# Channel mix in the block of retention and cross attention, and another order of work in a step of relative attention

## The diff under test

The layer functions of retention, cross attention and channel mix now give programs for one block; each is a generator that is advanced step by step. Channel mix loads at step 27 of cross attention, and its step -2 stands beside step 36 of cross attention (whose last step is 41). It takes its batches from HBM as soon as cross attention has stored each one, and uses banks that cross attention has given free: in its first batches one bank each for r and v, later two. Its tiles lie where retention's own were. In relative attention the turning of the second two probabilities moves to the end of TensorE's step and its copies to the start of the next; the first turning of the distances moves ahead of the values, and VectorE's copy of it ahead of the fourth bias addition.

```diff
-def channel_mix_layer(nc, mem, bank, ident_in, x_in, x_out, w, nb):
+def channel_mix_layer(nc, mem, bank, ident, before, x_out, w, nb):
...
     def turn_bank(b):
+        return bank[2 + b % 2]
+
+    def k_bank(b):
         return bank[b % 2]
+    def late(b):
+        return b >= 4 and b % 2 == 1
     def r_bank(b):
-        return bank[4 + b % 2]
+        return bank[4 if late(b) else 6]
     def v_bank(b):
-        return bank[6 + b % 2]
+        return bank[5 if late(b) else 7]
+    def same_bank(b):
+
+        return b - 2 if b >= 6 else b - 1 if 1 <= b <= 4 else None
+    def take_x(sp, b):
+        before["give_x"](sp, b, xin[:, b % XS], x_loaded[b % XS])
...
@@ relative attention, scalar @@
+                if (U := turn_of(s - 1)) is not None:
+                    keep_turned(U, 2)
                 if (U := turn_of(s)) is not None:
                     keep_turned(U, 0)
                 if (U := scores_of(s)) is not None:
                     exponentials(U, 0)
-                if (U := turn_of(s)) is not None:
-                    keep_turned(U, 2)
-                if (U := scores_of(s)) is not None:
                     exponentials(U, 1)
@@ relative attention, vector @@
+                if (U := turn_of(s - 1)) is not None:
+                    keep_turned(U, 3)
                 if (U := scores_of(s)) is not None:
                     add_bias(U, 0)
                 if (U := turn_of(s)) is not None:
                     keep_turned(U, 1)
                 if (U := scores_of(s)) is not None:
                     add_bias(U, 1)
+                    add_bias(U, 2)
+                if (U := dist_of(s)) is not None:
+                    dve.wait_ge(wT_mm, 2 * U + 1)
...
+                    dve.tensor_copy(wT[:, U % 2, 0].rearrange("p r s -> p (r s)"), bank[6][:]).then_inc(wT_dve, 1)
                 if (U := scores_of(s)) is not None:
-                    add_bias(U, 2)
                     add_bias(U, 3)
-                if (U := turn_of(s)) is not None:
-                    keep_turned(U, 3)
...
-                if (U := dist_of(s)) is not None:
-                    dve.wait_ge(wT_mm, 2 * U + 1)
...
@@ relative attention, tensor @@
                 if (U := turn_of(s)) is not None:
                     turn_probs(U, 0)
                     turn_probs(U, 1)
+                if (U := dist_of(s)) is not None:
+                    turn_dist(U, 0)
                 if (U := values_of(s)) is not None:
                     values(U)
-                if (U := turn_of(s)) is not None:
-                    turn_probs(U, 2)
-                    turn_probs(U, 3)
                 if (U := table_of(s)) is not None:
                     table(U, s)
...
                 if (U := dist_of(s)) is not None:
-                    turn_dist(U, 0)
                     turn_dist(U, 1)
...
+                if (U := turn_of(s)) is not None:
+                    turn_probs(U, 2)
+                    turn_probs(U, 3)
@@ the block @@
+def first_layers(nc, mem, bank, ident_in, x_in, x_mids, x_out, w_first, w_second, w_third, nb):
+
+    LOADS_2, OPEN_2, LOADS_3, OPEN_3 = 8, GROUPS * nb, 27, GROUPS * nb + 3
+    LAST_2 = GROUPS * nb + 9
...
+    def chained(name, engine):
+        steps_2, steps_3 = second[name](engine), third[name](engine)
...
+        for s in range(5, LAST_2 + 1):
+            next(steps_2)
+            if s == (LOADS_3 if name == "sync" else OPEN_3) or s > OPEN_3:
+                next(steps_3)
+        for steps in (steps_2, steps_3):
+            for _ in steps:
+                pass
```

More of the change, by code:

```diff
@@ L142, in normalise, with retention_layer @@
                               ALU.subtract, ALU.mult) for t in range(TT)]
-def retention_layer(nc, mem, bank, ident_in, x_in, x_out, w, nb):
+def retention_layer(nc, mem, bank, ident, room, ident_in, x_in, x_out, w, nb):
     def sb(name, shape, dt=F32):
@@ L677, in retention_layer, with cross_attention_layer @@
     programs = dict(sync=sync, gpsimd=gpsimd, scalar=scalar, vector=vector, tensor=tensor)
-    return programs, dict(ident=ident, room=room, last=UNITS + 9, end_of=end_of, take_x=take_x, scores_read=scores_read,
+    return programs, dict(end_of=end_of, take_x=take_x, scores_read=scores_read,
                           far_taken=far_taken, sums_taken=sums_taken, chunks_taken=chunks_taken,
                           results_taken=results_taken)
-def cross_attention_layer(nc, mem, bank, before, x_out, w, nb):
+def cross_attention_layer(nc, mem, bank, ident, room, before, x_out, w, nb):
     def sb(name, shape, dt=F32):
@@ L808, in sync @@
             yield
-        for k in range(2):
-            sp.wait_ge(stored[k], 16 * (nb // 2))
     def gpsimd(pool):
@@ L1088, in cross_attention_layer, with give_x, ring_taken, work_taken @@
     programs = dict(sync=sync, gpsimd=gpsimd, scalar=scalar, vector=vector, tensor=tensor)
-    return programs, dict(take_x=take_x, held=XS)
-def channel_mix_layer(nc, mem, bank, ident_in, x_in, x_out, w, nb):
+    def give_x(sp, b, to, done):
+        sp.wait_ge(stored[b % 2], 16 * (b // 2 + 1))
+        sp.dma_start(to, batch_of(x_out, b)).then_inc(done, 16)
+    def ring_taken(engine, units):
+        engine.wait_ge(probs_ready, 4 * units)
+    def work_taken(engine):
+        engine.wait_ge(x_used, nb)
+    def sums_taken(engine):
+        engine.wait_ge(oU_ready, UNITS)
+    return programs, dict(take_x=take_x, held=XS, give_x=give_x, ring_taken=ring_taken, work_taken=work_taken,
+                          sums_taken=sums_taken)
+def channel_mix_layer(nc, mem, bank, ident, before, x_out, w, nb):
     XS = 4
+    UNITS = GROUPS * nb
     def sb(name, shape, dt=F32):
@@ L1106, in channel_mix_layer @@
     xin, shifted = sb("xin", [XS, TT, D]), sb("shifted", [2, DC, SEQ + 1])
-    before, mixed = sb("before", [2, 2, DC, SEQ]), sb("mixed", [2, 2, DC, SEQ])
+    rest, mixed = sb("rest", [2, 2, DC, SEQ]), sb("mixed", [2, 2, DC, SEQ])
     r, relu_k, k_act = sb("r", [2, TT, D]), sb("relu_k", [2, DC, SEQ]), sb("k_act", [2, DC, SEQ])
@@ L1110, in channel_mix_layer @@
     st, mv, ve, rs = sb("st", [TT, 6]), sb("mv", [2, TT, 2]), sb("ve", [2, 2]), sb("rs", [2, 2])
-    ident_loaded, mu_loaded, weights_loaded, consts = (sem("ident_loaded"), sem("mu_loaded"), sem("weights_loaded"),
-                                                       sem("consts"))
+    mu_loaded, weights_loaded, consts = sem("mu_loaded"), sem("weights_loaded"), sem("consts")
     x_loaded, stored = [sem(f"x_loaded{k}") for k in range(XS)], [sem(f"stored{u}") for u in range(2)]
-    turned, xT_ready, before_ready, mixed_ready = (sem("turned"), sem("xT_ready"), sem("before_ready"),
+    turned, xT_ready, rest_ready, mixed_ready = (sem("turned"), sem("xT_ready"), sem("rest_ready"),
                                                    sem("mixed_ready"))
@@ L1127, in turn_bank @@
     def turn_bank(b):
+        return bank[2 + b % 2]
+    def k_bank(b):
         return bank[b % 2]
-    def k_bank(b):
-        return bank[2 + b % 2]
+    def late(b):
+        return b >= 4 and b % 2 == 1
     def r_bank(b):
-        return bank[4 + b % 2]
+        return bank[4 if late(b) else 6]
     def v_bank(b):
-        return bank[6 + b % 2]
[L1139 to L1167, removed]
@@ new lines, in v_bank, with sync @@
+        return bank[5 if late(b) else 7]
[3 more added lines that the diff above has]
+        before["give_x"](sp, b, xin[:, b % XS], x_loaded[b % XS])
+    def sync(sp):
+        for b in range(2):
+            take_x(sp, b)
+        sp.dma_start(mu[:], w["mu"]).then_inc(mu_loaded, 16)
+        weights = load_all(sp, weights_loaded, [(wk[:], w["wk"]), (wr[:], w["wr"]), (wv[:], w["wv"])])
+        for b in range(2, XS):
+            take_x(sp, b)
+        yield
+        for s in STEPS:
+            if (b := batch(s - 1)) is not None:
+                if b + XS < nb:
+                    sp.wait_ge(x_used, b + 1)
+                    take_x(sp, b + XS)
+                sp.wait_ge(y_ready, b + 1)
+                sp.dma_start(batch_of(x_out, b), yout[:, b % 2]).then_inc(stored[b % 2], 16)
+            yield
+        sp.wait_ge(weights_loaded, weights)
+        for u in range(2):
+            sp.wait_ge(stored[u], 16 * (nb // 2))
@@ L1168, in _, with gpsimd @@
+    def gpsimd(pool):
+        pool.wait_ge(x_loaded[0], 16)
+        pool.memset(shifted[:, :, :, 0:1], 0.0)
+        pool.memset(half[:], -0.5)
+        pool.drain()
+        pool.wait_ge(mu_loaded, 16)
+        pool.tensor_scalar(mu_rest[:], mu[:], -1.0, 1.0, ALU.mult, ALU.add).then_inc(consts, 1)
+        yield
+        for s in STEPS:
+            if (b := batch(s - 1)) is not None:
                 pool.wait_ge(var, b + 1)
                 pool.tensor_tensor(rs[:, b % 2], ve[:, b % 2], half[:], ALU.pow).then_inc(rstd, 1)
-        @block.scalar
@@ L1172, in _ @@
[L1172 to L1252, removed]
-                    turn(pe, tiles(turn_bank(b)), xin[:, b % XS], ident).then_inc(turned, 1)
```

(160 more changed lines are left out.)

9 lines of the change are left out of this document (3 added, 6 removed).

## What the kernel has to compute

```python
x = _layernorm(x + retention(x, ...))
x = _layernorm(x + cross_attention(x, ctx_1024, ctx_1024, ...))
x = _layernorm(x + channel_mix(x, ...))
x = _layernorm(x + relative_attention(x, ...))
x = _layernorm(x + mlstm(x, ctx_1024, ctx_1024, ...))
x = _layernorm(x + peer(x, ...))

# channel_mix
x_prev = concatenate([zeros((B, 1, C)), x[:, :-1, :]], axis=1)
xr = mu_r * x + (1.0 - mu_r) * x_prev
xk = mu_k * x + (1.0 - mu_k) * x_prev
r = sigmoid(einsum('btc,dc->btd', xr, W_r))
k_act = square(relu(einsum('btc,dc->btd', xk, W_k)))
out = r * einsum('btc,dc->btd', k_act, W_v)

# relative_attention: 16 heads of 16, distances clipped to -64..64
score = einsum('bhqd,bhkd->bhqk', q, k) + einsum('bhqd,qkd->bhqk', q, rel_emb_k[dist])
attn = softmax(score, axis=-1)
ctx = einsum('bhqk,bhkd->bhqd', attn, v) + einsum('bhqk,qkd->bhqd', attn, rel_emb_v[dist])
out = ctx @ W_out + b_out
```

## Where the time went without the edit

| what | before |
|---|---|
| median of three runs (lowest, highest) | 1909.27 us (1908.36, 1912.04) |
| profiled execution, its own time / its span | 1910.99 / 1909.2 us |
| TensorE busy, VectorE busy, ScalarE busy | 85%, 63%, 35% |
| last matmul of cross attention ends, first of mix starts | 590.6, 601.1 us |
| last matmul of mix ends, first of relative attention starts | 654.9, 665.5 us |
| mix, 616 to 636 us: TensorE, VectorE, ScalarE busy | 20.0, 18.7, 11.1 us |
| relative attention, 740 to 800 us: TensorE, VectorE, ScalarE busy | 51.2, 32.7, 32.2 us |
| the same: share of the DMA engines' time, rate | 0.86, 307 GB/s |
| relative attention, 740 to 1040 us: TensorE idle before the score matmuls | 20.7 us |

### Its profile

The page is one execution under the profiler, slowest core; times in us unless marked ns, Lnnn a source line. Parts: engine busy times, 40 slices in busy tenths (PEclk is TensorE's granted clock), DMA queues, the critical chain, the costliest instruction groups (busy, mean ns, idle before and its releaser), DMA issues. The chain is left out here.

```text
span 1909.2 us, 38543 instructions
## 1 busy us (share of the span) xinstructions
PE 1625.7 (85%) x14742; PEld 1272.6 (67%) x14742; DVE 1209.3 (63%) x3881; ACT 671.8 (35%) x1408; POOL 272.1 (14%) x240
## 2 busy tenths in 40 slices
PE   5799987899985778888888758489799999999998
PEld 4577766656654656666666547367678878878876
DVE  2555564455543835565665527835989888888894
ACT  3333232256553345555555423104222222222210
POOL 1444435100000110000000003400100100000010
PEclk9899998999997988999999976689899999999999
DMA  3100000001001278888888550062000000000000
GB/s 120 45 18 18 18 17 12 17 18 35 15 17 57 86 264 314 302 296 314 293 304 287 186 145 12 28 255 89 2 2 13 9 6 13 7 7 13 2 7 12
DMA packets 96613, 175.39 MB, mean 92 GB/s; under 512 B 16048, under 2 KB 80944, under 8 KB 91696
## 3 DMA queue, kind: packets, MB, share of 16 engines
q1 hardware_dynamic: 96432, 172.92, 26.0%
HBM read 93.07 MB, written 79.69 MB: 90 GB/s over the span
## 5 line engine op out<-in xcount | busy, mean ns | idle before, releaser
L104 PE MATMUL bank<-per_xT,per_down 128*128 128x256 f32 x1024 | 250.6, 390 | 2.3 <-ACT per_xT L2352 1.6
L2655 PE MATMUL bank<-per_up,per_act_w 128*128 128x256 f32 x1024 | 242.4, 382 | 0.0
L2655 PEld LDWEIGHTS bank<-per_up,per_act_w 128*128 128x128 f32 x1024 | 195.5, 192 | 27.0
L104 PEld LDWEIGHTS bank<-per_xT,per_down 128*128 128x128 f32 x1024 | 190.4, 192 | 29.9 <-issue 2.7
L2359 ACT ACTIVATE per_act_w<-bank 128x512 f32<-128x512 f32 x128 | 76.2, 597 | 364.2 <-PE bank L104 329.6
L1545 DVE CUSTOM_DVE_ANT_0 rel_summed<-bank,rel_bias 128x256 f32<-128x256 f32 x256 | 93.0, 421 | 60.2 <-PE bank L1659 47.0
L1460 ACT ACTIVATE rel_probs<-rel_summed,rel_low 128x256 f32<-128x256 f32 x256 | 114.1, 519 | 7.9 <-DVE rel_low L1545 7.8
L104 PE MATMUL bank<-ret_x2T,ret_w_in 128*128 128x256 f32 x384 | 96.9, 411 | 16.4 <-DVE ret_x2T L449 16.4
L910 DVE TENSOR_REDUCE xat_mx<-bank 128x2 f32<-128x512 f32 x128 | 79.5, 684 | 33.0 <-PE bank L958 32.9
L104 PEld LDWEIGHTS bank<-ret_x2T,ret_w_in 128*128 128x128 f32 x384 | 77.5, 207 | 30.8 <-DVE ret_x2T L449 11.6
L2338 POOL TENSOR_TENSOR per_sim<-per_sim,per_best_i 128x512 f32<-128x512 f32 x32 | 41.9, 1330 | 333.1 <-DVE per_sim L2472 333.1
(11 more groups left out here) (354 smaller groups left out, 3175.3 us busy)
## 6 DMA issues: line engine op xcount, KB each, us to landing
rel_qr_rows<-rel_qr SPq DMA_DIRECT2D x32, 1024.0 KB, 7.2
rel_p_rows<-rel_probs SPq DMA_DIRECT2D x32, 1024.0 KB, 5.3
rel_bias<-rel_qr_rows SPq DMA_DIRECT2D x64, 384.0 KB, 4.2
rel_by_dist<-rel_p_rows SPq DMA_DIRECT2D x64, 384.0 KB, 4.7
per_down<-in_per_down SPq DMA_DIRECT2D x1, 4096.0 KB, 25.4
per_up<-in_per_up SPq DMA_DIRECT2D x1, 4096.0 KB, 12.5
ret_xin<-in_x SPq DMA_DIRECT2D x8, 256.0 KB, 2.9
xat_cT<-in_contextT SPq DMA_DIRECT2D x8, 256.0 KB, 2.8
```

Of the source, the lines that this page charges most:

```text
L104: last = pe.matmul(dst, wt[:, c], src[:, c, :], start=c == 0, stop=c == DC - 1)
L2655: last = pe.matmul(tiles(bank[7])[:, t, :], act_w[:, n % 2, k, t * P:t * P + P], up[:, k, :], start=k == 0, stop=k == COLS - 1)
```

## Expected

The prediction took relative attention's steps as bound by the TensorE-VectorE hand-over, and channel mix's TensorE as without gaps at full clock. From 1909 us it took 20 for mix and 15 for relative attention: 1874 us, range 1862 to 1890.

## Measured

The kernel now needs 1.7% less time.

| what | before | changed |
|---|---|---|
| median (lowest, highest), four runs each | 1910.07 us (1908.36, 1912.04) | 1876.41 us (1873.57, 1881.54) |
| ratio, 95% interval | | 0.9831 (0.98 to 0.9861) |
| profiled execution, its own time / its span | 1910.99 / 1909.2 us | 1877.84 / 1876.0 us |
| first matmul of relative attention | 665.4 us | 650.9 us |
| from there to mLSTM's first matmul | 444.2 us | 431.2 us |

33.7 us less, 1.7%. In the profile 14.5 us of it (665.4 less 650.9) are gone when relative attention starts, 13.0 in that stage, and 5.7 in mLSTM and PEER, whose code is the same.

A forecast was written before the change was run, and what follows sets the result against it.

The forecast's parts named there:

- The term of 20 us: Channel mix: batch 0 starting 23 us earlier, less added work and waits, plus clock gain, makes 20 us less.
- that of 15 us: Relative attention: about 3 us less for each of eight batches, counted as 15 us, not 24, for busy DMA engines.
- Batch 0 can start near 584 us: Channel mix: first two mix steps fall beside cross attention's last probabilities, so batch 0 starts 23 us earlier.
- 3 to 4 us of cross attention's own work between mix batches, 3 us of mutual waits, 3 us back from the clock: Channel mix: turns and output projection cost 3 to 4 us, VectorE and ScalarE order 3; first batch's full clock returns about 3.
- The wait for the distances goes, about 1 us of the 1.1 comes back at the table: Relative attention: TensorE's 1.1 us copy wait per step goes; the later fourth bias addition returns about 1 us at the table.
- About 3 us less for each of eight batches, since two turns stand between batch work and scores: Relative attention: two turns of 1.2 us together fill TensorE's wait before the scores, about 3 us less per batch.
- DMA engines are 85% busy there, so 15 us, not 24: Relative attention: the gain over eight batches is counted as 15 us instead of 24 because DMA engines are 85% busy.
- The way to the other side: Relative attention: table wait 1.5 us longer in each of 32 steps, 48 us lost against 20 won, 1937 us; slower: 0.05.

## Review

### Why the prediction was right or wrong

The forecast was 1874 us, 20 us less in channel mix and 15 in relative attention; measured were 1876.41 against 1910.07. The main cause of the 33.7 us is idle time of TensorE that was filled, in two places. From cross attention's last values to the first matmul of relative attention the time fell from 86.1 to 69.1 us: 11.6 us less idle time, and 5.4 less busy time at a higher granted clock (0.93 for 0.81). In the stage of relative attention it fell from 444.2 to 431.2 us: TensorE's idle time lost 22.7 us, its busy time, which holds part of the new waits, rose by 9.7. Channel mix joined alone made the kernel 12.5 us faster, the new order of relative attention alone 11.6.

That the total came so close is in part luck. The term of 20 us measured 14.5 (the path up to relative attention's first matmul), that of 15 us 13.0; together 27.5 of 35. 5.7 us more came in mLSTM and PEER, whose code is the same and for which the forecast had no term; the same code took between 793.4 and 800.0 us in the profiles of all kernels here, and what sets it was not found.

**"Batch 0 can start near 584 us": this term missed.** Channel mix's first key matmuls were to start 23 us earlier, beside cross attention's last steps; they started at 588.35 us instead of 606.82. 2.4 us of the miss came from retention's part, which is late already before cross attention begins. The rest are waits in program order: VectorE normalised a batch of cross attention and mixed mix's first batch before it divided the last output, and TensorE waited 2.3 us for that. With mix in the shared block but opened only behind cross attention's last steps the kernel took 1886.89 us: of the 17 us of that stretch about half (8.3) is the removed block boundary with its early loads, half (8.6) the overlap.

**3 to 4 us of cross attention's own work between mix batches, 3 us of mutual waits, 3 us back from the clock: right as a sum, each of them too large.** From batch 0's key matmuls to the end of the last product the changed kernel takes 51.3 us (588.35 to 639.6), against 48.1 before. Cross attention's turns and output projection take 2.2 us there, the waits for VectorE's products grew from 0.5 to 2.7 us, and batch 0's first two groups of matmuls gave back 1.7 us at a higher clock (2.87 us for 3.75, 1.89 for 2.67).

**"The wait for the distances goes, about 1 us of the 1.1 comes back at the table": right in kind, too small, and half of its cause was missing.** The prediction saw TensorE's wait for VectorE's copy of the first turned distances go, and a new one appear where the table matmuls (query times band) need the bank that the fourth bias addition reads. Over the stage the wait for the copy fell from 34.4 to 3.8 us. The table grew from 1.23 to 2.50 us in the steps compared, by 1.3 us; over the stage the turned distances shrank by 31.5 us of busy and idle time and the table grew by 40.4, a loss of some 9 us where a small gain was forecast. The prediction put the new wait down to VectorE's copy, which now stands ahead of the fourth addition. That copy costs 0.6 us: put behind the fourth addition it makes the table 1.91 us and the stage 13.0 us shorter (median 1867.53 us). But with only the turning of the second two probabilities moved, and the copy where it was before, the table takes 2.4 us too: it waits because the 1.2 us of turns no longer stand ahead of it (0.5 us of the 2.4 are there because the first turning of the distances does not stand ahead of it either).

**"About 3 us less for each of eight batches, since two turns stand between batch work and scores": right as a gross figure.** Idle before the scores fell from 27.7 to 5.9 us over the stage, 2.7 us a batch.

**"DMA engines are 85% busy there, so 15 us, not 24": the discount fitted, the reason did not carry it.** The DMA share rose from 0.84 to 0.90 over 300 us of the stage, and VectorE's waits for loaded bias from 2.4 to 6.0 us. But the DMA queues were not what held the stage at 431 us: with VectorE's copy behind the fourth addition it took 418.2 us, at a DMA share of 0.84 over the stage instead of 0.82. The larger part of the discount lies on TensorE: the 9 us lost between distances and table, and slower batch matmuls. They also wait for ScalarE's copies of the table (up to 0.7 us before the output projection). The sum of 15 thus came close to the 13.0 of the profiles while one of its terms was misattributed.

**The way to the other side** (VectorE falls behind, and the kernel takes 1937 us) was near in size, by another mechanism: it is what either move does alone. With mix joined and the old order the kernel took 1897.90 us. With only the distances moved (their first turning and its copy early) it took 1938.68: the early turning delays the turning of the second two probabilities, ScalarE waits for that one, and its copies of the table end 9.4 us after the start of the scores instead of 8.8; TensorE waits 34.7 us in 300 for them. ScalarE was never part of the prediction's account of a step, which speaks of TensorE and VectorE alone. With only the second two probabilities moved to the step's end the kernel took 1919.11 us: ScalarE's copies end at 7.7 us, but the table's new wait and the old wait of 0.99 us for VectorE's copy of the distances both stand in the step, and TensorE then runs at half clock. With both moves it took 1876.41: moving the turns takes ScalarE's wait out of the step, moving the distances takes VectorE's copy out of TensorE's way.

The Trainium skill, "TensorE: Matmul & The Clock Gate", Part 1, says that the clock follows how busy TensorE has been recently. The sum of idle time does not order these kernels so: with the second two probabilities alone moved TensorE was idle 16% of the stage (469.0 less 393.4 us busy) at a granted clock of 0.85, before 21% (444.2 less 353.0) at 0.91. Waits counted as busy blur the first number.

### What to carry to other kernels

Where every engine works in program order, moves in a step can pay for each other: ask of each which filler it takes away from where it stood as well as what it covers where it goes. Walk one step through all engines to the end of the chain (turning, copy, exponentials, table copy, next scores), not only to the first wait: here ScalarE's copies ended 0.1 us before the next scores began, right behind the wait that one hoped to win. Join two stages with an overlap and not just a common block: each gave about half of 17 us here.

### What the runs showed of the hardware that was not expected

- Waits of about 1 us went with a half clock on TensorE in one order and not in another. With the second two probabilities alone moved to the step's end the granted clock was 0.82 from 816 to 818 us, behind 0.99 us of idle and a table that took 1.2 us more than its work, and 0.50 from 818 to 820 us, while TensorE was busy all the time. The slow matmuls behind the wait cost as much as the wait: two groups together took 3.8 us where the full clock needs 2.7 (1.23 and 1.47). In the kernel before TensorE was idle for 0.94, 1.22, 0.99 and 1.82 us at a time between 819 and 842 us, and the granted clock was 1.00 in every window of 2 us. So the length of one gap does not decide it; what does is not shown here.
- The same order varied between executions: the stage of relative attention in its old order took 444.2 us at a granted clock of 0.91 and 451.4 at 0.90, the new order 431.2 at 0.90, 434.5 at 0.88 and 437.0 at 0.87.
